# A two-layer gated cross-attention block: VectorE's order in the opening, and TensorE transposes for the last two tiles

**Profiler page.** One profiled execution on the slowest core, in us unless ns is written; L12 is line 12 of the kernel. 1 busy time (PEld: TensorE's weight loads), 2 busy tenths in 40 slices (PEclk: granted clock), 3 DMA queues, 4 the chain that ended last, 5 costly groups with the idle time before them and its releaser, 6 DMA issues. The chain is left out here.

```text
span 934.5 us, 32489 instructions
## 1 busy us (share of the span) xinstructions
PE 906.0 (97%) x11654; PEld 736.1 (79%) x11654; DVE 811.1 (87%) x2348; ACT 742.8 (79%) x1617; POOL 652.9 (70%) x1184
## 2 busy tenths in 40 slices
PE   6999999999999999999899999999999999999996
PEld 3888788788889999998786777777777777777774
DVE  6898888899979998899778988898988868888886
ACT  5888888888887777776676788788878877888885
POOL 5787878776635566565989878778786638777773
PEclk9999999999999999999999999999999999999999
DMA  3501010100000000000000000000000003333333
GB/s 117 189 26 48 26 47 26 47 14 26 13 2 2 1 1 2 1 1 1 2 13 14 14 26 14 26 14 14 26 14 14 4 7 66 82 78 80 78 78 82
DMA packets 54270, 31.15 MB, mean 33 GB/s; under 512 B 38368, under 2 KB 46816, under 8 KB 54112
## 3 DMA queue, kind: packets, MB, share of 16 engines
q1 hardware_dynamic: 54112, 29.08, 11.7%
HBM read 16.48 MB, written 4.19 MB: 22 GB/s over the span
## 5 line engine op out<-in xcount | busy, mean ns | idle before, releaser
L1011 DVE TENSOR_REDUCE smax<-score 128x16 f32<-128x1024 f32 x128 | 156.6, 1224 | 44.7 <-PE score L1441 23.9
L1382 PEld LDWEIGHTS bank<-vb,prob_t 128*64 128x64 f32 x4096 | 130.2, 138 | 49.4 <-issue 40.9
L1023 DVE TENSOR_TENSOR prob<-score,smax 128x512 f32<-128x512 f32 x256 | 163.4, 680 | 0.4
L657 ACT ACTIVATE prob_t<-bank 128x512 f32<-128x512 f32 x256 | 139.1, 595 | 20.2 <-PE bank L1357 6.5
L652 ACT ACTIVATE prob<-prob 128x512 f32<-128x512 f32 x256 | 147.5, 632 | 5.4 <-DVE prob L1023 5.4
L1382 PE MATMUL bank<-vb,prob_t 128*64 128x18 f32 x4096 | 142.5, 212 | 0.1
L1357 PE MATMUL bank<-const,prob 128*128 128x128 f32 x1024 | 133.8, 274 | 0.7 <-DVE x_all L1124 0.7
L1357 PEld LDWEIGHTS bank<-const,prob 128*128 128x128 f32 x1024 | 116.4, 141 | 1.8 <-DVE x_all L1124 1.1
L736 ACT ACTIVATE eb_t<-eb,gwt 128x128 f32<-128x128 f32 x256 | 81.5, 390 | 40.0 <-POOL eb_acc L503 26.3
L663 ACT ACTIVATE o_t<-bank,b_col 128x128 f32<-128x128 f32 x128 | 48.8, 381 | 65.9 <-PE bank L1357 65.7
L435 POOL TENSOR_SCALAR kj<-k_sb,const 128x512 f32<-128x512 f32 x124 | 85.2, 694 | 20.7 <-issue 20.7
(11 more groups left out here) (171 smaller groups left out, 2335.3 us busy)
## 6 DMA issues: line engine op xcount, KB each, us to landing
ctx_t<-in_ctx SPq DMA_DIRECT2D x32, 256.0 KB, 2.7
x_all<-in_x SPq DMA_DIRECT2D x16, 256.0 KB, 3.4
out_x<-x_all SPq DMA_DIRECT2D x64, 64.0 KB, 1.8
ew<-in_ew SPq DMA_DIRECT2D x2, 512.0 KB, 6.0
q2t<-q2b SPq DMA_TRANSPOSE x64, 2.5
f_cw<-in_f_cw SPq DMA_DIRECT2D x1, 768.0 KB, 7.6
w_t<-in_w_attn SPq DMA_DIRECT2D x2, 256.0 KB, 4.2
f_w<-in_f_w SPq DMA_DIRECT2D x2, 256.0 KB, 7.0
```

The costliest lines, as they stand in the source:

```text
L657: act.activation(prob_t[:, 4 * half:4 * half + 4, :].rearrange("p i q -> p (i q)"), bank[(PT, PT2)[half]], ACT.Copy).then_inc(s["p_copied" ...
L1011: dve.tensor_reduce(smax[:].rearrange("p (r h) -> p r h", r=RH), sc, AX.X, ALU.max).then_inc(s["smax_done"], 1)
L1023: dve.tensor_tensor(prob[:, par, half * 512:(half + 1) * 512].rearrange("p (r h k) -> p r h k", r=2, k=S), sc[:, g], m.unsqueeze(3).to_bro ...
L1382: last = pe.matmul(bank[OV][q, i * 2 * VW:(i + 1) * 2 * VW], prob_t[:, i, q], vb[:, k // G, v0 + b * NPAIR + i, :, :].rearrange("p h v -> ...
```

**Timings so far.**

- time, median of 3 (lowest, highest): 936.67 us (935.26, 936.72)
- the profiled execution's own time, its span: 936.35 us, 934.5 us
- busy share: PE, DVE, ACT, POOL: 97%, 87%, 79%, 70%
- granted TensorE clock, mean: 0.996 of full speed
- DMA transposes q2t<-q2b, issue to landing: 64, median 2.5 us
- scores of tile 0, on TensorE: start 12.66, take 0.69 us
- scores of tile 4, on TensorE: start 29.82, after 0.24 us of waiting for VectorE
- GpSimd's last copies of the keys for tiles 4 to 7 (kj, x2): start 25.41, end 26.78
- ScalarE reads a 128x512 bank with a bias (k_sb, at 8.96): 0.69 us
- last update of x_all, end; end of the span: 932.56; 934.5

**Reference program.**

```python
# x, ctx: 128 batches x 64 positions x 128, f32; 16 heads of 8
x = x + tanh(g_xattn[0]) * xattn_L0(layernorm(x), ctx, ctx)       # softmax attention
x = x + tanh(g_ffn[0])   * moe_L0(layernorm(x))                   # 4 experts, 1 to 4 of them per token
x = x + tanh(g_xattn[1]) * xattn_L1(layernorm(x), ctx, ctx, mask)
x = x + tanh(g_ffn[1])   * ffn_L1(layernorm(x))

def ffn_L1(x):                       # 128 -> 512 -> 128
    h = bit_linear(x, w1)            # activations rounded to 8-bit integers, ternary weights
    h = depthwise_conv1d(h, conv_w, conv_b)      # 3 taps along the sequence
    return bit_linear(silu(h), w2)   # silu(h) rounded to integers: q = round(h * 127 / max|h|)
```

**Modification.** In the opening VectorE writes vb's ones columns ahead of the key copies instead of behind them. It then takes the statistics of tiles 8, 9 and 10, the maximum and the subtraction of tile 0, the bias scaling, the statistics of tile 11 and then of tile 12; before, the four statistics and the bias came ahead of the first maximum. At the end the tiles from LAST = 62 on leave the DMA transpose out: TensorE transposes GpSimd's f32 values into bank 4 or 7, ScalarE reads that bank, subtracts the rounding constant and writes q2t in bf16, and the products go to banks 0 and 1 instead of bank 6, without the wait for the update of the tile before.

```diff
--- before.py
+++ after.py
@@ -192,7 +192,7 @@
             mx_tr mx_copied mx_hi_done mx_lo_done hid_mm gate_mm relu_v relu_a gate_v exp_gate gate_done
             eb_mult eb_v eb_added y_mm y_v
             x_max h_max sc_v sc_ready sc_late sc_set q1_done xq_ready xq_tr xhi_copied xlo_done
-            conv_mm hpre_done silu_done q2_ready
+            conv_mm hpre_done silu_done q2_ready q2_tr q2_copied
             q2_int out_mm x_out""".split()
         s = {n: sem(n) for n in names}
         x_in = [sem(f"x_in{i}") for i in range(2)]
@@ -291,6 +291,12 @@
         def q2t_loads(t, par):
 
             return 8 * t + 16 - 8 * par
+
+        LAST = T - 2
+
+        def out_ps(t):
+
+            return bank[6 if t < LAST else t % 2][:, 0:P]
 
         def shifted(taps, par, k):
 
@@ -379,7 +385,7 @@
             run_tiles(sp, attention1, 2, 0, T=NG)
 
             def ffn(t, par, has):
-                if has(0):
+                if has(0) and t < LAST:
 
                     in_registers(sp, t + 1, t - 1)
                     sp.wait_ge(s["const_in"], 16)
@@ -882,13 +888,20 @@
                 act.activation(q2b[:, par, :], q2[:, par, :], ACT.Identity, bias=const[:, C_NRND:C_NRND + 1])\
                     .then_inc(s["q2_int"], 1)
 
+            def copy_q2(t, par):
+
+                wait(act, "q2_tr", t - LAST + 1)
+                wait(act, "out_mm", t - 1)
+                act.activation(q2t[:, par, :], bank[(PT, PT2)[par]], ACT.Identity, bias=const[:, C_NRND:C_NRND + 1])\
+                    .then_inc(s["q2_copied"], 1)
+
             def ffn(t, par, has):
                 if has(-1):
                     silu(t - 1, 1 - par)
                 if has(2):
                     quantise(t + 2, par)
                 if has(-2):
-                    integers(t - 2, par)
+                    (copy_q2 if t - 2 >= LAST else integers)(t - 2, par)
                 if has(2):
                     copy_xq(t + 2, par)
 
@@ -951,14 +964,15 @@
             dve.wait_ge(s["const_in"], 16)
             dve.tensor_copy(ident16[:], const[:, C_ID2:C_ID2 + P]).then_inc(s["ident16_done"], 1)
             dve.wait_ge(s["vb_set"], 1)
+            for par in range(2):
+                dve.tensor_copy(vb[:, par, :, :, HD],
+                                const[:, C_H:C_H + 2].unsqueeze(1).to_broadcast([P, G * BT * NPAIR, 2]))\
+                    .then_inc(s["vb_set"], 1)
             dve.wait_ge(s["k_ready"], G)
             for h in range(JH):
                 dve.tensor_scalar(kj[:, 0, h, :], k_sb[:], const[:, C_J + h:C_J + h + 1], None, ALU.mult)\
                     .then_inc(s["kj_ready"], 1)
-            for par in range(2):
-                dve.tensor_copy(vb[:, par, :, :, HD],
-                                const[:, C_H:C_H + 2].unsqueeze(1).to_broadcast([P, G * BT * NPAIR, 2]))\
-                    .then_inc(s["vb_set"], 1)
+
             def scale_bo(L):
                 dve.tensor_scalar(bo_row[:, L, :], bo_row[:, L, :], tg[:, L:L + 1], None, ALU.mult)\
                     .then_inc(s["setup_v"], 1)
@@ -1255,9 +1269,13 @@
                 dve.wait_ge(s["tanh_done"], 2)
                 scale_bo(0)
 
-            attention1 = attention(1)
-            run_tiles(dve, attention(0), 12, 0, first=-4, before={
-                0: first_bias,
+            attention0, attention1 = attention(0), attention(1)
+            lead_in(attention0, -4, -2, mod=8)
+            attention0(0, 0, lambda k: k == 0)
+            first_bias()
+            lead_in(attention0, -1, -1, mod=8)
+            attention0(0, 0, lambda k: k == 12)
+            run_tiles(dve, attention0, 12, 0, first=1, before={
                 T - 16: lambda: scale_bo(1), T - 15: masks, T - 14: thresholds,
                 T - 12: lambda: group_stats(0, 0), T - 11: lambda: means(0),
                 T - 10: lambda: group_stats(1, 1), T - 9: lambda: means(1),
@@ -1286,7 +1304,7 @@
                 if has(-5):
                     wait(dve, "out_mm", t - 4)
                     wait(dve, "sc_late", t - 4)
-                    dve.scalar_tensor_tensor(out=x_tile(t - 5), in0=bank[6][:, 0:P], scalar=sc_l[:, o:o + 1],
+                    dve.scalar_tensor_tensor(out=x_tile(t - 5), in0=out_ps(t - 5), scalar=sc_l[:, o:o + 1],
                                              in1=x_tile(t - 5), op0=ALU.mult, op1=ALU.add).then_inc(s["x_out"], 1)
                 if has(-3):
                     wait(dve, "x_out", t - 4)
@@ -1683,12 +1701,21 @@
                 if has(2):
                     transpose_xq(t + 2, par)
                 if has(-4):
-                    pe.wait_ge(q2t_in[par], q2t_loads(t - 4, par))
-                    wait(pe, "x_out", t - 4)
+                    if t - 4 >= LAST:
+                        wait(pe, "q2_copied", t - 4 - LAST + 1)
+                    else:
+                        pe.wait_ge(q2t_in[par], q2t_loads(t - 4, par))
+                        wait(pe, "x_out", t - 4)
                     for c in range(FC):
-                        last = pe.matmul(bank[6][:, 0:P], q2t[:, par, c * P:(c + 1) * P], f_w2t[:, c, :],
+                        last = pe.matmul(out_ps(t - 4), q2t[:, par, c * P:(c + 1) * P], f_w2t[:, c, :],
                                          start=(c == 0), stop=(c == FC - 1))
                     last.then_inc(s["out_mm"], 1)
+                if has(-2) and t - 2 >= LAST:
+
+                    wait(pe, "q2_ready", t - 1)
+                    for c in range(FC):
+                        last = tr(bank[(PT, PT2)[par]][:, c * P:(c + 1) * P], q2[:, par, c * P:(c + 1) * P])
+                    last.then_inc(s["q2_tr"], 1)
 
             def first_xq():
                 pe.wait_ge(s["v_ready"], 2 * T)
```

**After the run.** The edit hardly moved the run time (-0.29%).

The changed kernel takes 933.98 us (median of 20 runs, 931.84 to 935.36) where the kernel before takes 936.66 us (20 runs, 934.88 to 938.69): ratio 0.9971, 95% interval 0.9963 to 0.9978, some 2.7 us faster. The profiled execution took 931.84 us, the fastest of the 20, with a span of 930.1 us. The 4.4 us from there to the span of before are more than the change is worth; the experiments show where the rest lies.

A forecast was written before the change was run, and what follows sets the result against it. The end was taken as one chain from GpSimd's last values through ScalarE and the DMA transpose to TensorE. Gains of 2.3 us there and 1.1 in the opening, 3.4 of 936.67, gave 933.3 us, between 931.9 and 935.0.

The forecast's parts named there:

- the second term: Opening, up to the scores of tile 4: about 1.1 us of the earlier maxima's lead remain as gain.
- The end, forecast 2.3 us: Last tile, GpSimd's values to TensorE's multiply: 1.5 us instead of 3.74, multiply near 929.3 instead of 931.56, 2.3 us less.
- 1.1 us of the opening's lead survive GpSimd's late start: Opening: GpSimd starts near 17.4, not 15.52; tile 4's keys end at 28.7, before its scores at 29.82; 1.1 us survive.
- The lead before tile 4: Opening, VectorE: moved vb copies, statistics and bias bring the first maximum 1.5 us earlier, the second some 1.2 to 1.4.
- The price of 0.82 us for the vb copies: Opening, VectorE: the two vb copies, 0.82 us, move into its idle time before the key copies.
- The way to a slower kernel that was named: Late GpSimd start costs 2 us through keys and next groups' normalisation, bank hand-overs eat the end's gain: 937.0 us.

**Why the prediction was right in its sum and wrong in one of its two terms.**

The measured outcome, 2.7 us less (936.66 to 933.98 us, ratio 0.9971), comes from the end. With only the end changed the kernel took 933.05 us beside 935.82 (ratio 0.9971 again, interval 0.9961 to 0.9982); with only the opening changed 935.79 beside 935.82 (ratio 0.9993, interval 0.9983 to 1.0002). The forecast was 933.3 us, from 2.3 us at the end and 1.1 in the opening, between 931.9 and 935.0. The total lay in that range, which the end alone reaches (936.67 less 2.3 is 934.4); the second term is not borne out.

- **The end, forecast 2.3 us: right.** The forecast put 1.5 us between GpSimd's last values and the multiply, where the DMA transpose had needed 3.74. The changed kernel has 1.49: four transposes 0.66, ScalarE's read of the bank 0.69, three hand-overs. Nothing on TensorE stood in the way, as forecast: tile 61's multiply ends at 925.77, the values come at 925.81. In all the end became 2.48 us shorter; the 0.21 us that the sum lacked are the last multiply at full clock (0.40 us, was 0.61 at a granted clock of 0.50 behind the long waits). That part is not certain: with unused matmuls added in the opening, the changed kernel had its last multiply at half clock too, 0.61 us. The Trainium skill, in "VectorE: DVE Perf Modes", Rules for kernel authors, says that a 128x128 transpose belongs on TensorE if it may land in PSUM, and to the DMA crossbar otherwise. Taken strictly, that rule leaves this one to the DMA, as q2t has to stand in SBUF; here the measurement decides for TensorE even with the read behind it, 0.66 + 0.69 us against 2.5 us from issue to landing.

- **That 1.1 us of the opening's lead survive GpSimd's late start: the step that failed.** The forecast moved GpSimd's start by 1.9 us (15.52 to 17.4), its keys of tile 4 from 26.78 to 28.7, and held them against scores of tile 4 at 29.82. That 29.82 belongs to an execution in which TensorE ran at half clock from 19 to 22 us and VectorE's copies were slow, so that the scores came late. With the old opening at full clock GpSimd starts at 13.84 and the scores of tile 4 at 27.55; with the new one it starts at 16.63, 2.8 us later (2.3 in the pair of the next point, 13.87 to 16.14), and the scores wait 0.92 us for its keys. From tile 3's maximum to tile 4's it is 4.21 us, with the old order 3.53. With one of GpSimd's four key copies given to VectorE it is 3.75 us, which shows GpSimd's keys as the cause of two thirds of the difference at least.

- **The lead before tile 4, forecast 1.5 and 1.2 to 1.4 us at the first and second maximum: there, but smaller.** The cleanest pair of traces is that of the whole change (in the kernel that differs from it only by matmuls filled in near 453 us) and that of the vb copies moved alone: full clock, key copies from 9.33 and 9.35 us on, 1.68 us long in both. There, moving statistics and bias behind the first subtraction brings the second 0.35 us earlier (16.99 against 17.34) and tile 3's 0.36 (24.30 against 24.66). At tile 4 GpSimd has taken back that and 0.33 us more (28.52 against 28.19); by tile 24 nothing is left either way (104.72 against 104.68). The vb copies alone, moved ahead of the keys, bring 0.49 us at the first maximum, 0.20 at the second and nothing by tile 24 (104.68 against 104.58). One reason why the second maximum gains so little: in the changed kernel its scores are there at 16.71, but the bias, three statistics and two means keep VectorE until 17.45, more work than the wait held.

- **The durations of the opening were those of an execution that had gone badly.** Four key copies took 2.75 us and two vb copies 0.82 us in the profile of before; with the same code in the run that changes only the end they took 1.67 and 0.42 us. In the slow case the first key copy took 0.49 us, ahead of GpSimd's normalisation, and the three beside it 0.83 to 0.84 each; in the changed kernel only the last of the four was so slow. In the quick case the copies came first, and it was GpSimd's step that took 0.95 us instead of 0.61. The price of 0.82 us for the vb copies was thus twice what they cost in the quick case. The Trainium skill, in "SBUF — State Buffer", Who interferes with whom, says that VectorE's copy and tensor_scalar can take the port pair that it shares with GpSimd, and that whoever comes second is blocked. By that rule, the traces agree: one or the other is longer, by 0.35 us in a key copy and 0.34 in GpSimd's step. That the port is the cause was not tried by itself.

- **The rest of the 4.4 us between the two profiled spans is the run, not the change.** At tile 24 of the first phase the two traces lie 1.85 us apart (107.04 and 105.19), at the start of the second attention phase 1.90, and the end adds its 2.48. Without the half clock and the slow copies the old opening reached tile 24 at 104.58, ahead of the changed kernel. The change's profile is moreover of the fastest of 20 executions: the two quickest (931.84, 931.95) had a mean granted clock of 0.999, the slowest (935.36) one of 0.992. One more stretch of 3.4 us at half clock, which neither of these two traces has, costs about 1.5 us in the middle of the kernel: the same work took 55.6 us in traces without it and 57.1 to 57.3 in those with it. With TensorE's idle stretch of 2.47 us just ahead of that place filled with unused matmuls, the changed kernel took 932.44 us (6 runs, 936.82 for the kernel before beside it), but four of the six still had a mean clock below 0.998.

The way to a slower kernel that was named, through the late GpSimd, was the right place and too large a price: it was put at 2 us, and the distance between tiles 3 and 4 grew by 0.68.

What stays open: the medians cannot tell the opening's effect from none, nor rule out the 1.1 us (interval 1.6 us faster to 0.2 slower); against it stand single traces of each kernel. A fall of the clock in the opening may meet the two orders differently (tile 24 at 105.83 with the new order and a fall, 107.04 with the old order, a fall and the slow copies). How often falls and slow copies happen was not counted.

**What to carry to other kernels.**

At the tail of a pipeline count the whole path from value to use, not the operation: a DMA transpose costs its issue and landing once nothing overlaps it (3.74 us from value to multiply here), and four TensorE transposes with one ScalarE read replace it in 1.5 us as soon as TensorE is idle. Work that is moved behind a first result is free only up to the wait that it fills, and it delays whoever else waited for it; look at the second result, and at the other engine's start. Before pricing an opening from one trace, compare the durations of its instructions with the same form elsewhere in it, and look at the granted clock: a copy that is slow beside another engine's work, or a stretch at half clock, is a price of that execution, and the slack that it gives to an engine that was not slowed is not there in the next.

**What the runs showed of the hardware.**

- At an idle stretch of TensorE of 2.47 us in the expert phase 3.4 us at half clock began in five of seven traces, and not in the other two; filled, the clock stayed at 1.00 in the one trace. TensorE had been nearly without a pause before it. The Trainium skill, in "TensorE: Matmul & The Clock Gate", HAM oscillation, describes kernels whose TensorE falls back to half clock after waiting for data. By that rule, the traces agree, and they add that the same wait of the same kernel need not bring the fall.
- A fall in the expert phase, where TensorE has hardly a pause, costs 1.5 us (57.1 to 57.3 us for work that took 55.6 without it); one in the opening put the second maximum at 18.60 us where the same opening without it had 17.45, and tile 24's at 105.83 instead of 105.19.
- The same four VectorE key copies took 1.67 or 1.68 us in five traces, 2.03 in two and 2.75 in one: 0.48 to 0.49 us for a copy, and 0.83 to 0.84 for each that started while GpSimd was in its normalisation of 128x256 pieces.
